# Layer 0 of a two-layer convolution network: normalising the next chunk's rows ahead of the first unit's squares

## The edit

In ScalarE's program, the normalising of the next chunk's rows of the same image moves from behind `squares(head, i, 0)` to in front of it. For the last chunk of an image, where the next rows are the next image's, it stays behind. No instruction is added or taken away, and no other engine's program is touched.

```diff
@@ -675,10 +675,10 @@
                     if tail is not None:
                         move_o(tail, i, 0, pC, (o,))
                         move_o(tail, i, 1, pC, (o,))
-                    squares(head, i, 0)
                     if i + 1 < NCH:
                         normalise(head, i + 1)
-                    elif nxt is not None:
+                    squares(head, i, 0)
+                    if i + 1 == NCH and nxt is not None:
                         normalise(nxt, 0)
                     for u in range(2):
                         def between():
```

## The computation

```python
# x: (8, 192, 128, 128) float32, 4 heads
def _gn(v, G=32, eps=1e-5):
    g = v.reshape(B_, G, C_ // G, H_, W_)
    m = jnp.mean(g, axis=(2, 3, 4), keepdims=True)
    s = jnp.var(g, axis=(2, 3, 4), keepdims=True)
    return ((g - m) / jnp.sqrt(s + eps)).reshape(v.shape)

def _L0_conv_ref(x, w_qkv, w_dw, w_proj, temperature):
    qkv = conv2d(conv2d(x, w_qkv), w_dw, groups=3 * c, pad=1)
    q, k, v = (_to_heads(t, b, h, w) for t in jnp.split(qkv, 3, axis=1))   # (b, head, w, c_per * h)
    q = q / jnp.maximum(jnp.linalg.norm(q, axis=-1, keepdims=True), EPS)
    k = k / jnp.maximum(jnp.linalg.norm(k, axis=-1, keepdims=True), EPS)
    attn = jax.nn.softmax(jnp.einsum('bnwd,bnvd->bnwv', q, k) * temperature, axis=-1)
    out = jnp.einsum('bnwv,bnvd->bnwd', attn, v)
    ...
    return conv2d(out, w_proj)

x = x + _L0_conv_ref(_gn(x), ...)
x = x + _L1_conv_ref(_gn(x), ...)
```

## Where the time went without the edit

| | before |
|---|---|
| median of 3 runs | 8772.08 us (8761.54 to 8776.88) |
| profiled execution, its own time | 8751.77 us |
| span in the profile | 8750.2 us |
| PE busy | 7205.5 us (82%) |
| DVE (VectorE) busy | 6951.7 us (79%) |
| ACT (ScalarE) busy | 4038.3 us (46%) |
| mean granted TensorE clock | 0.902 of full speed |

### Its profile

How to read it: one execution, slowest core, us unless ns; L and a number is a source line. 1 busy time by engine, 2 the same in 40 slices (tenths; PEclk the granted TensorE clock), 3 DMA queues, 4 the chain that set the end, 5 groups by cost and what they waited for, 6 DMA issues and landing times. The chain is left out here.

```text
span 8750.2 us, 134889 instructions
## 1 busy us (share of the span) xinstructions
PE 7205.5 (82%) x50084; PEld 3581.2 (41%) x50084; DVE 6951.7 (79%) x6439; ACT 4038.3 (46%) x6533; POOL 434.8 (5%) x774
## 2 busy tenths in 40 slices
PE   5887888888788888888888889998888838787666
PEld 2344444444444444444444444445323314476222
DVE  7998999999899899989989999994365657433344
ACT  3554554555455455545545545552777732232000
POOL 0000000000000000000000000000022210000000
PEclk9888999999999999999999999998767759898788
DMA  3111222222222122222212221114565535565999
GB/s 105 41 39 51 74 69 60 76 69 68 65 70 73 55 78 73 62 70 73 73 56 77 71 61 46 57 51 124 150 161 144 146 81 136 113 90 79 340 356 338
DMA packets 356234, 879.24 MB, mean 100 GB/s; under 512 B 87342, under 2 KB 148191, under 8 KB 335967
## 3 DMA queue, kind: packets, MB, share of 16 engines
q1 hardware_dynamic: 283998, 598.79, 25.3%
q0 software_dynamic: 52224, 172.28, 7.1%
q10 hardware_dynamic: 19456, 100.68, 2.9%
HBM read 586.06 MB, written 285.47 MB: 100 GB/s over the span
## 5 line engine op out<-in xcount | busy, mean ns | idle before, releaser
L756 DVE SCALAR_TENSOR_TENSOR dwo<-y,wdw,dwo 128x1016 f32<-128x1016 f32 (+1 forms) x4096 | 4903.3, 1269 | 27.1 <-ACT dwo L576 17.7
L312 PE MATMUL py<-xA,wqA 128*128 128x512 f32 (+2 forms) x2640 | 1285.1, 653 | 253.3 <-ACT xB L547 232.9
L567 ACT ACTIVATE y<-py 128x512 f32<-128x512 f32 (+2 forms) x1056 | 589.0, 583 | 1292.7 <-PE py L323 785.0
L667 ACT ACTIVATE sq<-dwo 128x1024 f32<-128x1024 f32 x512 | 541.7, 1058 | 943.5 <-PE pS L375 541.1
L323 PE MATMUL py<-xB,wqB 64*128 64x512 f32 (+2 forms) x2640 | 866.0, 639 | 40.1 <-ACT y L567 25.0
L312 PEld LDWEIGHTS py<-xA,wqA 128*128 128x128 f32 (+1 forms) x2640 | 412.5, 188 | 884.2 <-issue 738.9
L384 PE MATMUL pS<-dwo 48*128 48x128 f32 x8192 | 553.5, 288 | 168.7 <-DVE dwo L756 168.6
L384 PEld LDWEIGHTS pS<-dwo 48*128 48x128 f32 x8192 | 502.6, 196 | 367.8 <-DVE dwo L756 307.8
L1769 PE MATMUL pp<-ct,w2s 96*128 96x512 f32 x768 | 451.9, 751 | 229.6 <-DMA pxA<-x 228.8
L576 ACT ACTIVATE dwo<-y,wdw 128x1024 f32<-128x1024 f32 x512 | 557.6, 1139 | 0.0
L425 PE MATMUL pC<-aT,vT 128*48 128x128 f32 x7680 | 487.7, 281 | 50.7 <-ACT o L637 44.8
(11 more groups left out here) (226 smaller groups left out, 8531.9 us busy)
## 6 DMA issues: line engine op xcount, KB each, us to landing
rA<-x_in SPq DMA_DIRECT2D x138, 512.0 KB, 4.5
x<-rA SPq DMA_DIRECT2D x128, 512.0 KB, 2.8
fxA<-x SPq DMA_DIRECT2D x128, 512.0 KB, 4.4
pxA<-x SPq DMA_DIRECT2D x64, 1024.0 KB, 29.2
out<-pxA ACTq DMA_DIRECT2D x64, 1024.0 KB, 9.5
xA<-x_in SPq DMA_DIRECT2D x112, 512.0 KB, 4.0
sA<-x_in POOLq DMA_DIRECT2D x112, 512.0 KB, 4.2
rB<-x_in SPq DMA_DIRECT2D x276, 128.0 KB, 4.7
```

The lines of the kernel that those rows point to most:

```text
L312: return pe.matmul(out, w, xA[:, s, c * W:(c + k) * W], start=start, stop=not start)
L567: act.activation(y[:, t, r0:r0 + k, :], py[n % 2][:, 0:k * W], ACT.Copy).then_inc(y_moved, 1)
L667: act.activation(sq[:], dwo[:, t].rearrange("p r w -> p (r w)"), ACT.Square).then_inc(sq_ready, 1)
L756: dve.scalar_tensor_tensor(out=out, in0=y[:, t, dh:dh + R, lo + dw - 1:hi + dw - 1], scalar=wdw[:, t, 3 * dh + dw:3 * dh + dw + 1], in1=ou ...
```

## Measured

Change in run time: -1.2%.

The changed kernel takes 8666.72 us (median of 4 runs, 8660.37 to 8684.71), the kernel before 8774.48 us (4 runs, 8761.54 to 8797.31): a ratio of 0.988 with a 95% interval of 0.986 to 0.9899, or 88 to 123 us less.

The account below looks back on a forecast made before the run. VectorE, nearly always busy in layer 0, was taken as the bound, so only its waits could return: 108 us from short waits plus 12 us from long ones, 120 us, giving 8652 us, range 8610 to 8715.

Parts of the forecast that it names:

- The waits: Residual add behind the second unit's taps: VectorE waits there for TensorE's projection, 221.6 us in 87 waits.
- The room on ScalarE: Before the first square ScalarE idles 2.86 us; the moved normalising, 2.03 us, fits there, so squares start no later.
- each gives back at most 1.75 us: Waits at the residual add: products start 1.75 us earlier, returning all of 0.67 or 1.51 us, not all of 2.32.
- bonus: First products: if shorter idle time keeps TensorE's clock up, the waits' remainders vanish too, towards 8615 us.
- the sum: Residual add's waits in layer 0: 108 us from short ones plus 12 us from long ones, 120 us returned.
- 130 us in 80 short waits: Residual add: what remains of its waits after 91 us for seven long ones, about 1.6 us each.
- the 13.0 us taken as the longest: Long wait by the softmax in each of seven passes with a tail: at most 13.0 us, together 91 us.
- not 108: Short waits at the residual add: about 1.35 us returned from each of 80, 108 us.
- not 12: Long waits by the softmax in seven passes: 1.75 us returned from each, 12 us.
- The way to slower: Before the second unit's products of dwo: gathered idle time lowers the clock in every chunk, 8855 us; slower 0.03.

## Review

### Why the prediction was right in its time and wrong in its main step

The forecast was 8652 us (8610 to 8715) and faster with a chance of 0.91; measured were 8666.72 us. It argued that VectorE waits for TensorE's projection, that TensorE is late there by 1.75 us of idle time in front of the next chunk's first products, and that moving the normalising into ScalarE's idle time gives those 1.75 us back.

**Main cause.** The time came from TensorE's clock. Before, the idle time of 1.7 us in front of a chunk's first products was followed by half the clock in 55 of 100 chunks, mostly in every second one, in the last pass in runs of three: the products then took 2.92 to 3.68 us instead of 1.98, and in the last pass the add waited 2.32 us instead of 0.67, 1.65 us more. In the other 45 chunks the idle time was the same and the clock stayed up; in the earlier passes the add behind them then mostly did not wait (32 of 36 chunks). With the order of before and only two matmuls of no use put where TensorE idled, the kernel took 8671.93 us against 8760.97, a ratio of 0.9903 beside the change's 0.988, and layer 0's chunks took 5941.0 us beside the change's 5942.9 and 6026.9 before. The products started no earlier behind the work ahead of them in that run.

**The waits were read rightly.** The forecast put VectorE's loss at the residual add behind the second unit's taps. There VectorE waited 1.51 us in the chunk at 4056.73 us before, and in the like chunk at 3963.05 us after the change it does not wait. From 700 to 5860 us these waits fell from 166.4 us in 72 to 76.3 us in 16.

**The room on ScalarE was read rightly.** The normalising, 1.24 + 0.80 us, fits into the 2.86 us that ScalarE idled, and 0.88 us of it is left. With 1.44 us of other work put into the changed kernel where the normalising had been, the time stayed at 8663.5 us, so ScalarE's own timing was not the gain.

**The step that failed: "each gives back at most 1.75 us", as the worth of an earlier start.** The forecast took the 1.75 us by which the products start earlier as what returns, and the clock only as a bonus behind the sum, towards 8615 us. (By its own terms 22 us of the short waits were left for that bonus, 8630 us.) The run with the idle time filled shows it the other way round: a kept clock gives nearly the whole gain, and the earlier start is not needed for it. At full clock the start's own share can be seen in two places. In the last pass a chunk took 42.40 us with the idle time filled and 41.64 us with the change, 0.76 us less. The one long wait of each of seven passes, behind the tail image's softmax, came to 68.0 us in all with the idle time filled and to 52.9 us with the change. Over all of layer 0 this did not show, because the changed kernel waits longer inside that softmax (98.7 us in seven waits from 700 to 5800 us, against 75.3 us with the idle time filled). What stays open is whether an earlier start at a clock still low would have been enough by itself; by the forecast's arithmetic 1.75 us would also have covered the waits of 1.5 us, but no run separates the two in that direction.

**The sum was mis-sized in three terms.** It took 130 us in 80 short waits. But 15 of the 87 waits, 55.2 us, lay behind the last chunk, where nothing moves, and the 13.0 us taken as the longest of the seven long ones was among these. The seven themselves held 75.2 us, so the other 65 held 91 us. With 76.3 us left after, 52.9 of them in the seven long ones, about 68 us of the short ones came back, not 108, and 22 us of the long ones, not 12: in the chunk at 5279 us before, the wait of 11.48 us fell to 7.28, since the first products there had run at the low clock too (3.13 us before, 1.98 after). And 9 us returned as longer waits inside the softmax. That makes about 81 us of DVE's waits, near the 84 us by which the chunks became shorter. That the forecast of 8652 us came within 15 us of the measured time is in part luck: the chunks gave about 84 us in place of 120, mostly through the clock, and another 24 us between the medians have no term in the sum.

**The rest of the 108 us between the medians is not in these traces.** Both profiled executions of the kernel before, 8751.77 and 8748.22 us, are at the short end of its times (8747 to 8797 us). Over seven further executions of it the longest had the lowest mean clock, 0.898 at a span of 8780.9 us, and the shortest the highest, 0.904 at 8745.7. Where in those executions the time went was not recorded. In one trace of a changed kernel with as low a clock (the one with other work on ScalarE, 0.898, 8689.35 us) it lay in layer 1, which took 2656 us there against 2633 to 2635 in the pair before and after; whether that holds for the kernel before is not shown.

**The way to slower happened off the path.** The forecast's strongest risk was that TensorE's idle time gathers in front of the products of dwo (VectorE's filtered tiles), that the clock falls there in every chunk, and that this costs 1.65 us in some 50 more chunks. The idle time does gather there, and in some chunks the clock falls: these products' waiting for VectorE rose from 168.6 to 343.0 us, and in the chunk at 4006.61 us of the changed kernel they took 3.27 us instead of 2.06, behind 2.05 us of idle time, at a granted clock of 0.58 over 4 us. But VectorE was already past the add when this began (4006.47 us), and the next chunk's products behind it, at 4012.58 us, ran in 1.98 us again, so VectorE did not wait for it in that chunk.

The Trainium skill, in "TensorE: Matmul & The Clock Gate", section "HAM oscillation — how this bites in real kernels", describes a kernel whose TensorE waits in each tile, falls back to the slow clock and starts each tile cold. This case's trace agrees in kind, with 1.68 us of waiting and a clock of 0.57 behind it, but only in part of the chunks: behind the same 1.68 us other chunks kept 1.00.

### What to carry to other kernels

An idle time of TensorE is priced by itself and by the clock behind it: compare the duration of the same form right after the wait with its duration elsewhere (3.42 against 1.98 us here), and put that difference into the sum first. When two causes go together, as an early start and a kept clock do, a run that fills the idle time with work of no use takes them apart. And before waits of one row are summed, cut the window to the stretch that the change reaches; a quarter of this row lay outside it.

### What the runs showed of the hardware that was not expected

Idle times of 1.68 us in front of the same instruction, in chunks of the same work, were followed by full clock in one chunk and by 0.57 of it in the next. Over layer 0 of before, the products behind 1.67 to 1.79 us ran slow in 55 of 100 chunks. With half of the normalising in front, 0.62 us was not followed by a low clock in the chunk at 3999.09 us, nor by a longer mean of the products over the kernel (611 ns). With two matmuls of no use in the idle time (1.56 us of TensorE's time), a clock of 1.00 held over 467 us.
